# Gate logits of a Trainium2 kernel's last stage: GpSimd's products and sums in halves in place of TensorE's product of four columns

## Chip, cores and metric

One core of one Trainium2 chip runs the whole program in one launch. The metric is the device time of a run in microseconds (us); for a kernel, the median over its runs. Engines are named PE (TensorE; PEld is its weight load), DVE (VectorE), ACT (ScalarE), POOL (GpSimd) and SP (SyncE, here only a DMA queue).

## What is computed

The reference has 128 graphs of 64 nodes with 128 features (8192 tokens) and runs four parts, each added to its input: a normalised graph convolution, attention with routed experts (top 2 of 8), a masked graph attention, and a last feed-forward part. The change lies in that last part. Cut to what matters:

```
x = x + _L1_gnn_ref(_layernorm(x), nodemask, adj, W)
x = x + _L1_ffn_ref(_layernorm(x), ...)

def _L1_ffn_ref(x, ...):
    all_out = _experts_mlp(x, eW1, eb1, eW2, eb2, eW3, eb3)     # four experts
    shared  = _shared_mlp(x, sW1, sb1, sW2, sb2, sW3, sb3)
    gates = softmax(x @ gW + gb)                                # gW is 128 x 4
    topv, topi = top_k(gates, 2)
    topw = softmax(topv)
    return shared + sum over the two of topw * all_out[topi]
```

The gate logits x @ gW + gb are four numbers for each token.

## The kernel before

The program has four stages one after the other; the last one, `last_round` (L1276 to L1750), holds both remaining parts. It treats the 8192 tokens as 16 groups g of 4 tiles of 128 tokens (GT = 4, G = 16). Tokens lie on the 128 partitions, so a group's activations are 128x512 (4 tiles of 128 features). All arithmetic except a few bf16 helpers is float32.

Each engine has its own `body(i, q)` in `last_round`, and `run` calls it for i = 0 to 20 through `pipeline` (L93): the first turns and the last five are written out, those between are a loop with four turns in its body. In turn i every engine works on several groups at different depth: group i-1 is picked together and normalised for the first time, i-2 gets its graph scores, i-3 its attention output (`av`) and second normalisation, i-4 its gates and the first layers of the experts, i-5 the experts' output layer. The order of work on each engine is the order written in its body; semaphores (`wait_ge`, and `need`, the same wait left out for counts of zero or less) tie the engines. There is no planner.

What the change touches and the argument follows, turn i:

- DVE (`vector`, L1388): `pick` of group i-1 (L1413, eight instructions of 128x128, each x + weight*got, with the tensors x and got in SBUF); then for i-3 the add of `av_ps` (L1499) and `moments` (L1475, L1481); for i-5 the two products e2g = e2 * wide_ps (L1508); for i-1 `moments` again; and then `gates` for i-4 (L1416 to L1470), a chain of 26 small instructions on 128x16 or 128x4, each waiting for the one before. It starts with L1432, which adds the bias to the logits that PE left in PSUM, and ends with L1469, which signals `gate_ok`. Between its steps `between` and `sums` put the score work of i-2 (L1519, L1521, L1530, L1533, L1546, L1548, L1550; 128x256) and the last add of i-5 (L1538).
- POOL (`gpsimd`, L1367): only `rsqrt`, four instructions on 128x4 (L1372, L1373, L1375 with the power, L1377), first for i-3 and then for i-1. Each needs DVE's `moments`.
- ACT (`scalar`, L1559): copies of PSUM results, both normalisations (L1568: z2 of group i-3 needs POOL's first four, z of i-1 its second four), the exponentials and the relus (L1564). Its order is z2 of i-3, the gates' exponential (L1602), z of i-1, the scores' exponential (L1613), then h1's relu and the experts' relus, then the copies of `gateT` (L1636) and, in the next turn, `attT` (L1578).
- PE (`tensor`, L1639): attention transposes, `av` (L1675), the gates spread to 128x512 (L1683), the transpose of z2 (L1689), the score weights (L1695), then **L1701**, the logits: four products of a 128x128 tile of z2T with the 128x4 gate weights into bank 5 of PSUM, which signal `gl_done`; the scores (L1708); the output layer of i-5 (L1717, L1719, L1720), which waits for e2g; the first layers of i-4 (L1726, L1644 with a wait for `gl_ok` ahead of the third, L1736, L1648); and last the transposes of the gates (L1745), which wait for `gate_ok`.

`c.w13` (L1785), the third stage's expert weights in SBUF, isn't read any more in the last stage.

Of the kernel before, what the change touches and what calls it, by code (L numbers as in the profile page):

```python
# [16 lines left out]
ALU = mybir.AluOpType  # L17
# [1258 lines left out]
def last_round(nc, c, ctx, sem_of):  # L1276
# [3 lines left out]
    def sb(name, shape, dt=F32):  # L1280
        return ctx.enter_context(nc.sbuf_tensor("e_" + name, shape, dt))
# [10 lines left out]
    e1 = sb("e1", [P, SE, GT * P]); e2 = sb("e2", [P, 2, GT * P]); e2g = sb("e2g", [P, 2, GT * P])  # L1292
    gl = sb("gl", [P, GT, SE]); ga = sb("ga", [P, GT, SE]); o1 = sb("o1", [P, GT, SE]); o2 = sb("o2", [P, GT, SE])
    gv = sb("gv", [P, GT, SE])
    v1 = sb("v1", [P, GT]); v2 = sb("v2", [P, GT]); km = sb("km", [P, GT]); gd = sb("gd", [P, GT])
    gw1 = sb("gw1", [P, GT]); gw2 = sb("gw2", [P, GT])
    gate = sb("gate", [P, GT, SE + 1]); rest = sb("rest", [P, GT, SE + 1])
# [13 lines left out]
    def tiles(bank):  # L1311
        return ps[:, bank, :].rearrange("p (t f) -> p t f", f=P)
# [1 line left out]

    wide_ps, h1_ps, h2_ps, gateT_ps = [ps[:, 0, :], ps[:, 1, :]], ps[:, 0, :], ps[:, 0, :], ps[:, 1, :]
    zT_ps, sim_ps = tiles(2), ps[:, 2, 0:GT * N].rearrange("p (t n) -> p t n", n=N)
    z2T_ps, wT_ps, gl_ps = tiles(3), ps[:, 4, :], ps[:, 5, 0:GT * SE].rearrange("p (t e) -> p t e", e=SE)
    out_ps, av_ps, attT_ps = tiles(6), tiles(7), ps[:, 7, 0:2 * P].rearrange("p (k f) -> p k f", f=P)
    e1_ps = [ps[:, 3, :], ps[:, 4, :], ps[:, 5, :], ps[:, 6, :]]
    e2_ps = [ps[:, 3, :], ps[:, 4, :]]  # L1320
# [1 line left out]
    def sem(name):  # L1322
        return sem_of("e_" + name)
# [13 lines left out]
    s.e1_done, s.e1_ok, s.e2_done, s.e2_ok = sem("e1_done"), sem("e1_ok"), sem("e2_done"), sem("e2_ok")  # L1337
    s.wide_done, s.e2g_ok, s.out_done, s.x2_ok = sem("wide_done"), sem("e2g_ok"), sem("out_done"), sem("x2_ok")
    s.chain, s.cleared = sem("chain"), sem("cleared")
    got_in = c.x_in  # L1340
    GOT = 16
    STEPS = 22

    def run(eng, body):
        pipeline(eng, body, LAG, unroll=U, lead=U - 1)
# [21 lines left out]
    def gpsimd(eng):  # L1367
        def rsqrt(g, k, stats, used, rstd_ok):
            eng.wait_ge(stats, 2 * g + 2)
            need(eng, used, g)  # L1370
            alone(eng, c.passed)
            eng.tensor_scalar(minus[:, k], mv[:, k, :, 0], -1.0, None, ALU.mult)  # L1372
            eng.tensor_scalar(var[:, k], mv[:, k, :, 1], 1.0, EPS, ALU.mult, ALU.add).then_inc(rstd_ok, 1)  # L1373
            eng.wait_ge(rstd_ok, 3 * g + 1)
            eng.tensor_tensor(rstd[:, k], var[:, k], c.minus_half[:, 0:GT], ALU.pow).then_inc(rstd_ok, 1)  # L1375
            eng.wait_ge(rstd_ok, 3 * g + 2)
            eng.tensor_tensor(shift[:, k], minus[:, k], rstd[:, k], ALU.mult).then_inc(rstd_ok, 1)  # L1377

        def body(i, q):
            g = i - 3  # L1380
            if live(g):
                rsqrt(g, 1, s.stats2, s.z2_ok, s.rstd2_ok)
            g = i - 1
            if live(g):
                rsqrt(g, 0, s.stats, s.z_ok, s.rstd_ok)
        run(eng, body)

    def vector(eng):  # L1388
        eng.memset(gate[:, :, SE:SE + 1], 1.0).then_inc(s.cleared, 1)
        eng.wait_ge(c.late_in, c.late_count)  # L1390
        eng.wait_ge(c.mask_ok, 3 * G)
        eng.tensor_copy(pair16[:], c.tab[:, T_PAIR:T_PAIR + 2 * P]).then_inc(s.cleared, 1)
        eng.tensor_copy(ident16[:], c.ident).then_inc(s.cleared, 1)
        eng.memset(parts[:], 0.0).then_inc(s.cleared, 1)
# [21 lines left out]
        def gates(g, softmax, between, sums):  # L1416

            base, count = g * STEPS, [0]

            def step(*instructions):  # L1420
                for m in instructions:
                    count[0] += 1
                    m.then_inc(s.chain, 1)
                between()
                eng.wait_ge(s.chain, base + count[0])

            def wide(a):
                return a[:].unsqueeze(2).broadcast_to([P, GT, SE])

            rev = c.tab[:, T_REV4:T_REV4 + SE].unsqueeze(1).broadcast_to([P, GT, SE])  # L1430
            eng.wait_ge(s.gl_done, g + 1)
            eng.tensor_tensor(gl[:], gl_ps, c.gate_b[:].unsqueeze(1).broadcast_to([P, GT, SE]), ALU.add).then_inc(s.gl_ok, 1)  # L1432
            eng.wait_ge(s.gl_ok, g + 1)
            count[0] += 1
            eng.tensor_reduce(v1[:], gl[:], AX, ALU.max).then_inc(s.chain, 1)
            eng.wait_ge(s.chain, base + count[0])
            eng.tensor_tensor(gl[:], gl[:], wide(v1), ALU.subtract).then_inc(s.gx_in, 1)
            softmax()
            eng.wait_ge(s.gx_ok, 2 * g + 1)
            step(eng.tensor_reduce(v2[:], gl[:], AX, ALU.add))  # L1440

            step(eng.reciprocal(v1[:], v2[:]))
            step(eng.tensor_tensor(gv[:], gl[:], wide(v1), ALU.mult))
            step(eng.tensor_tensor(ga[:], gv[:], wide(v1), ALU.is_equal))
            step(eng.tensor_tensor(ga[:], ga[:], rev, ALU.mult))
            step(eng.tensor_reduce(km[:], ga[:], AX, ALU.max))
            step(eng.tensor_tensor(o1[:], ga[:], wide(km), ALU.is_equal))
            step(eng.scalar_tensor_tensor(gv[:], o1[:], NEG, gv[:], ALU.mult, ALU.add))
            step(eng.tensor_reduce(v2[:], gv[:], AX, ALU.max))
            eng.tensor_tensor(gd[:], v2[:], v1[:], ALU.subtract).then_inc(s.gx_in, 1)  # L1450
            step(eng.tensor_tensor(ga[:], gv[:], wide(v2), ALU.is_equal))
            step(eng.tensor_tensor(ga[:], ga[:], rev, ALU.mult))
            step(eng.tensor_reduce(km[:], ga[:], AX, ALU.max))
            step(eng.tensor_tensor(o2[:], ga[:], wide(km), ALU.is_equal))

            sums()
            eng.wait_ge(s.gx_ok, 2 * g + 2)
            step(eng.tensor_scalar(gw1[:], gd[:], 1.0, None, ALU.add),
                 eng.tensor_tensor(o2[:], o2[:], wide(gd), ALU.mult))
            step(eng.reciprocal(gw2[:], gw1[:]),  # L1460
                 eng.tensor_tensor(o2[:], o2[:], o1[:], ALU.add))
            step(eng.tensor_tensor(gate[:, :, 0:SE], o2[:], wide(gw2), ALU.mult))
            need(eng, s.gateT_done, g)
            whole = gate[:].unsqueeze(2).broadcast_to([P, GT, 3, SE + 1])
            left = rest[:].unsqueeze(2).broadcast_to([P, GT, 3, SE + 1])
            step(eng.tensor_copy(part(0), whole))
            step(eng.tensor_tensor(rest[:], gate[:], part(0)[:, :, 0], ALU.subtract))
            step(eng.tensor_copy(part(1), left))
            eng.tensor_tensor(part(2), left, part(1), ALU.subtract).then_inc(s.gate_ok, 1)  # L1469
            assert count[0] == STEPS  # L1470
# [88 lines left out]
    def scalar(eng):  # L1559
        eng.preload_act_table_set("exp_and_others")  # L1560
        eng.wait_ge(s.cleared, 12)

        def relu(out, in_, bias):
            return eng.activation(out, in_, ACT.Relu, bias=bias)  # L1564
# [74 lines left out]
    def tensor(eng):  # L1639
# [6 lines left out]
        def expert2(g, k):  # L1646
# [2 lines left out]
                               start=True, stop=True)  # L1649
            m.then_inc(s.e2_done, 1)  # L1650

        def body(i, q):
            b = q % 2
            g = i - 3
# [37 lines left out]
            if live(g):  # L1692
                eng.wait_ge(s.zT_ok, g + 1)
                need(eng, s.e2_ok, 2 * g - 4)
                eng.matmul(wT_ps, c.gnn_w[:], zT[:].rearrange("p t f -> p (t f)"), start=True, stop=True).then_inc(s.wT_done, 1)  # L1695
            g = i - 4
            if live(g):
                eng.wait_ge(s.z2T_ok, g + 1)
                need(eng, s.e1_ok, 4 * g - 1)
                for t in range(GT):  # L1700
                    m = eng.matmul(gl_ps[:, t, :], z2T[:, t * P:t * P + P], c.gate_w[:], start=True, stop=True)  # L1701
                m.then_inc(s.gl_done, 1)
            g = i - 2
            if live(g):
                eng.wait_ge(s.wT_ok, g + 1)
# [15 lines left out]
                m.then_inc(s.out_done, 1)  # L1721
            g = i - 4
            if live(g):
                eng.wait_ge(s.z2T_ok, g + 1)
                need(eng, s.e2g_ok, 2 * g)
                eng.matmul(h1_ps, c.sW1[:], z2T[:], start=True, stop=True).then_inc(s.h1_done, 1)  # L1726
                expert1(g, 0)
                if isinstance(i, int):
                    need(eng, s.wT_ok, min(g + 3, G))
                else:  # L1730
                    eng.wait_ge(s.wT_ok, g + 3)
                expert1(g, 1)
                eng.wait_ge(s.gl_ok, g + 1)
                expert1(g, 2)
                eng.wait_ge(s.h1_ok, g + 1)
                eng.matmul(h2_ps, c.sW2[:], h1[:], start=True, stop=True).then_inc(s.h2_done, 1)  # L1736
                need(eng, s.x2_ok, g)
                expert1(g, 3)
                eng.wait_ge(s.e1_ok, 4 * g + 2)
                expert2(g, 0)  # L1740
                eng.wait_ge(s.e1_ok, 4 * g + 4)
                expert2(g, 1)
                eng.wait_ge(s.gate_ok, g + 1)
                for t in range(GT):
                    m = eng.matmul(gateT_ps[:, t * P:t * P + P], parts[:, t], ident16[:], start=True, stop=True)  # L1745
                m.then_inc(s.gateT_done, 1)
# [176 lines left out]
```

## Time and profile before

| | us |
|---|---|
| median of 3 runs | 1037.09 |
| lowest and highest | 1035.79, 1042.21 |
| profiled execution, its own time | 1041.75 |
| profiled execution, span | 1039.9 |
| mean granted clock of TensorE in it | 0.931 of full speed |

The profile is of one execution; times in its rows are from the start of its span. 1.85 us of the profiled execution lie around the span. Busy over the whole span: PE 858.1, PEld 716.0, DVE 720.8, ACT 586.4, POOL 457.7 us. The last stage's first instruction on data starts at 728.4 us and its last at 1036.5 us. In timelines "x8" counts records merged into one row; a float32 product has two records. In brackets stands how long the engine sat idle ahead of a row and what ended that.

### The profile page before, as it was taken

To read this page: it belongs to the slowest core of one execution; us is meant where nothing else is said; L and a number is where in the kernel's file an instruction comes from. 1 tells how busy PE (TensorE), PEld (TensorE's weight loads), DVE (VectorE), ACT (ScalarE), POOL (GpSimd) and SP (SyncE) were. 2 spreads that over 40 slices of the span, in tenths; PEclk is the share of its full clock that TensorE was granted. 3 is DMA by queue.
4 is the path that set the end of the run, shared out by engine and by line. 5 is a ranking of instruction groups with operands and counts; after the bars stand their busy time and mean duration, and the time that the engine had idled before them with its cause. 6 is when DMAs were issued, how large, how long until landed. Compare 5 with 4: busy or idle time off the path is not lost.

```text
span 1039.9 us, 27191 instructions
## 1 busy us (share of the span) xinstructions
PE 858.1 (83%) x8353; PEld 716.0 (69%) x8354; DVE 720.8 (69%) x2411; ACT 586.4 (56%) x1456; POOL 457.7 (44%) x610
## 2 busy tenths in 40 slices
PE   1988578878878850999999999997469999999997
PEld 1877467767777740899999999996236565656554
DVE  2677567778777554577777777776668787778753
ACT  1566457656667530555666565664266666666653
POOL 2466412667767576265656565554212121212100
PEclk9998899999899855899999999999579999999999
DMA  9700000011111012322422222222301211111000
GB/s 235 201 2 1 1 2 2 25 58 36 35 41 41 32 47 70 99 70 69 111 59 59 63 59 61 58 62 62 99 0 33 61 43 51 42 50 41 12 21 21
DMA packets 73585, 55.49 MB, mean 53 GB/s; under 512 B 26178, under 2 KB 67095, under 8 KB 73367
## 3 DMA queue, kind: packets, MB, share of 16 engines
q1 hardware_dynamic: 62167, 32.73, 12.2%
q0 software_dynamic: 8448, 17.45, 5.1%
q10 hardware_dynamic: 2880, 4.19, 1.5%
q8 instruction: 46, 0.75, 0.3%
q14 instruction: 44, 0.36, 0.1%
HBM read 31.65 MB, written 22.69 MB: 52 GB/s over the span
## 4 chain that ended last, share of the span: by engine, by line
PE 61%; DVE 13%; issue 8%; ACT 8%; POOL 6%; DMA 2%; SPq 1%; DVEq 0%; ACTq 0%; POOLq 0%
PE d_ps L1199 18%; PE d_ps L1207 9%; PE e_ps L1644 5%; POOL rows L833 4%; PE e_ps L1648 3%; PE e_ps L1719 3%; ACT b_h L893 2%; PE e_ps L1717 2%; PE d_ps L1190 2%; PE e_ps L1675 2%; PE b_ps L1033 2%; PE b_ps L1006 2%; PE b_ps L986 2%; DVE e_st L1475 1%; PE e_ps L1736 1%
## 5 line engine op out<-in xcount | busy, mean ns | idle before, releaser
L1199 PE MATMUL d_ps<-d_rT,d_ws 128*128 128x128 f32 x1632 | 208.1, 278 | 0.2
L1199 PEld LDWEIGHTS d_ps<-d_rT,d_ws 128*128 128x128 f32 x1632 | 195.4, 194 | 2.7 <-DVE d_hid L1269 2.5
L1120 POOL DMA_INDIRECT rows<-d_y,d_home x136 | 133.0, 978 | 136.8 <-DVE d_home L1256 103.4
L833 POOL DMA_INDIRECT rows<-b_flat,b_slot x128 | 125.5, 980 | 37.8 <-issue 37.8
L1207 PE MATMUL d_ps<-w,d_hid 128*128 x816 | 113.4, 275 | 0.5 <-DVE d_hid L1269 0.5
L1265 DVE SCALAR_TENSOR_TENSOR d_u<-d_th,d_ps 128x384 f32<-128x384 f32 x136 | 75.4, 554 | 48.0 <-ACT d_th L1237 47.6
L1372 POOL TENSOR_SCALAR e_minus<-e_mv 128x4 f32<-128x4 f32 x32 | 7.5, 233 | 220.7 <-DVE e_mv L1481 218.7
L1224 ACT ACTIVATE d_y<-d_ps 128x128 f32<-128x128 f32 x136 | 37.7, 277 | 115.3 <-PE d_ps L1207 115.3
L1207 PEld LDWEIGHTS d_ps<-w,d_hid 128*128 128x128 f32 x816 | 102.1, 192 | 0.7 <-issue 0.7
L1568 ACT ACTIVATE e_z<-x,e_shift,e_rstd 128x128 f32 (+1 forms) x128 | 52.7, 482 | 59.5 <-POOL e_shift L1377 59.5
L1269 DVE SCALAR_TENSOR_TENSOR d_hid<-d_u,d_ps 128x384 f32<-128x384 f32 x136 | 75.3, 554 | 6.5 <-PE d_ps L1199 0.5
L1564 ACT ACTIVATE e_e<-e_ps,cols 128x512 f32<-128x512 f32 x96 | 64.2, 682 | 12.3 <-PE e_ps L1648 9.1
L1237 ACT ACTIVATE d_th<-d_ps 128x384 f32<-128x384 f32 x136 | 66.7, 490 | 2.9 <-PE d_ps L1199 1.5
L1231 ACT ACTIVATE d_ws<-w 128x341 f32 x136 | 66.5, 489 | 0.0
L1190 PE MATMUL d_ps<-tab,d_rows 128*128 128x128 f32 x136 | 38.5, 283 | 32.3 <-DMA d_rows<-rows 29.3
L1229 ACT ACTIVATE d_rT<-d_ps,cols 128x128 f32<-128x128 f32 x136 | 49.3, 362 | 21.7 <-PE d_ps L1190 21.7
L1644 PE MATMUL e_ps<-e_z2T,eW 128*128 128x512 f32 x128 | 60.8, 597 | 0.0
L1256 DVE SCALAR_TENSOR_TENSOR d_home<-d_rows,which 128x1 int32<-128x1 f32 x136 | 29.9, 220 | 32.6 <-PE d_ps L1190 30.9
L1260 DVE COPY d_ws<-w 128x341 f32 x136 | 49.4, 364 | 0.9
L1644 PEld LDWEIGHTS e_ps<-e_z2T,eW 128*128 128x128 f32 x128 | 24.3, 190 | 30.6 <-issue 30.6
L1190 PEld LDWEIGHTS d_ps<-tab,d_rows 128*128 128x128 f32 x136 | 19.7, 145 | 35.6 <-DMA d_rows<-rows 29.7
L1413 DVE SCALAR_TENSOR_TENSOR x<-e_got,weight,x 128x128 f32<-128x128 f32 (+1 forms) x128 | 36.4, 347 | 11.1 <-DMA e_got<-rows 6.2
(280 smaller groups left out, 2044.6 us busy)
## 6 DMA issues: line engine op xcount, KB each, us to landing
d_rows<-rows SPq DMA_DIRECT2D x136, 65.0 KB, 1.8
e_got<-rows SPq DMA_DIRECT2D x16, 512.0 KB, 3.9
out<-x SPq DMA_DIRECT2D x16, 256.0 KB, 2.4
w<-in_w SPq DMA_DIRECT2D x1, 2728.0 KB
rows<-d_y,d_home POOLq DMA_INDIRECT x136
rows<-b_flat,b_slot POOLq DMA_INDIRECT x128, 2.4
masked<-in_nodemask SPq DMA_DIRECT2D x16, 128.0 KB
adj<-in_adj SPq DMA_DIRECT2D x8, 128.0 KB, 8.6
```

The costliest lines, as they stand in the source:

```text
L833: eng.indirect_dma_start(c.routed, bass.IndirectOffsetOnAxis(ap=slot[:, par, k, t:t + 1], axis=0), flat[:, par, t, :], None).then_inc(scat ...
L1120: eng.indirect_dma_start(c.dram["rows"], bass.IndirectOffsetOnAxis(ap=home[:, g % (2 * U):g % (2 * U) + 1], axis=0), y[:, q, :], None).the ...
L1190: eng.transpose(rT_ps[1 - b], rows[:, (q - 1) % U, 0:D], c.ident[:]).then_inc(s.rT_done, 1)
L1199: m = eng.matmul(out[:, cols], ws[:, b, k, cols], rT[:, b], start=True, stop=True)
L1207: m = eng.matmul(y_ps[1 - b], hid[:, 1 - b, n * P:n * P + P], c.w2[:, bass.ds(e, 1), n, :].rearrange("p a f -> p (a f)"), start=(n == 0), ...
L1231: eng.activation(ws[:, 1 - b, 0, 0:HID], c.w13[:, bass.ds(e, 1), 0, :].rearrange("p a h -> p (a h)"), ACT.Copy)\
L1237: eng.activation(th[:, b], a_ps[b], ACT.Tanh, scale=0.5).then_inc(s.th_ok, 1)
L1265: eng.scalar_tensor_tensor(u[:, b], th[:, b], 1.0, a_ps[b], ALU.add, ALU.mult).then_inc(s.u_ok, 1)
L1269: eng.scalar_tensor_tensor(hid[:, b], u[:, b], 0.5, b_ps[b], ALU.mult, ALU.mult).then_inc(s.hid_ok, 1)
L1564: return eng.activation(out, in_, ACT.Relu, bias=bias)
L1568: m = eng.activation(out[:, t, :], c.x[:, bass.ds(g * GT + t, 1), :].rearrange("p a f -> p (a f)"), ACT.Identity, scale=rstd[:, k, t:t + 1 ...
L1644: eng.matmul(e1_ps[e], c.eW1[:, e, :], z2T[:], start=True, stop=True).then_inc(s.e1_done, 1)
```

## The change

The four products on PE go. Instead the gate weights are laid out once along the free axis, the same on all partitions (`gwb`, 128 x 4 x 128): DVE writes each weight column 128 times into `prod`, PE transposes the four blocks into bank 5, ACT copies them to `gwb`, and POOL, ACT and PE wait for their part of this through the semaphore `gw` ahead of their first turn. `prod` (128 x 4 x 4 x 128) lies in the memory of `c.w13`. Then in each turn, behind its two `rsqrt`, POOL multiplies each tile of z2 of group i-3 with all four weight rows (four instructions of 128x512) and adds halves three times (128x1024, 128x512, 128x256 elements), so that 16 partial sums for each token and gate stay. In the next turn DVE sums these 16 with a reduction of 128x256 to 128x16 and adds the bias from SBUF with one more instruction. On PE the wait for `gl_ok` goes, and the wait for `e1_ok` moves from the logits to ahead of h1.

```diff
+    gwb = sb("gwb", [P, SE, D])
+    prod = c.w13[:].rearrange("p a b h -> p (a b h)")[:, 0:GT * SE * D].rearrange("p (t e f) -> p t e f", t=GT, e=SE)
...
     def gpsimd(eng):
...
+        eng.wait_ge(s.gw, 3)
         def body(i, q):
...
+            g = i - 3
+            if live(g):
+                eng.wait_ge(s.z2_ok, g + 1)
+                need(eng, s.gl_ok, 2 * g - 1)
+                for t in range(GT):
+                    m = eng.tensor_tensor(prod[:, t], z2[:, (q - 3) % 2, t, :].unsqueeze(1).broadcast_to([P, SE, D]), gwb[:], ALU.mult)
+                m.then_inc(s.halved, 1)
+                for n in range(3):
+                    half = D >> n + 1
+                    eng.wait_ge(s.halved, 3 * g + n + 1)
+                    m = eng.tensor_tensor(prod[:, :, :, 0:half], prod[:, :, :, 0:half], prod[:, :, :, half:2 * half], ALU.add)
+                    m.then_inc(s.halved if n < 2 else s.gl_done, 1)
...
     def vector(eng):
...
+        eng.tensor_copy(prod[:, 0], c.gate_w[:].unsqueeze(2).broadcast_to([D, SE, P])).then_inc(s.gw, 1)
...
             eng.wait_ge(s.gl_done, g + 1)
-            eng.tensor_tensor(gl[:], gl_ps, c.gate_b[:].unsqueeze(1).broadcast_to([P, GT, SE]), ALU.add).then_inc(s.gl_ok, 1)
-            eng.wait_ge(s.gl_ok, g + 1)
+            eng.tensor_reduce(gl[:].rearrange("p t e -> p (t e)"), prod[:, :, :, 0:D >> 3].rearrange("p t e f -> p (t e) f"), AX, ALU.add)\
+               .then_inc(s.gl_ok, 1)
+            eng.wait_ge(s.gl_ok, 2 * g + 1)
+            eng.tensor_tensor(gl[:], gl[:], c.gate_b[:].unsqueeze(1).broadcast_to([P, GT, SE]), ALU.add).then_inc(s.gl_ok, 1)
+            eng.wait_ge(s.gl_ok, 2 * g + 2)
...
     def scalar(eng):
...
+        eng.wait_ge(s.gw, 2)
+        eng.activation(gwb[:], gwb_ps, ACT.Copy).then_inc(s.gw, 1)
...
     def tensor(eng):
...
+        eng.wait_ge(s.gw, 1)
+        for e in range(SE):
+            m = eng.transpose(gwb_ps[:, e, :], prod[:, 0, e, :], c.ident[:])
+        m.then_inc(s.gw, 1)
...
-                eng.wait_ge(s.z2T_ok, g + 1)
-                need(eng, s.e1_ok, 4 * g - 1)
-                for t in range(GT):
-                    m = eng.matmul(gl_ps[:, t, :], z2T[:, t * P:t * P + P], c.gate_w[:], start=True, stop=True)
-                m.then_inc(s.gl_done, 1)
...
+                need(eng, s.e1_ok, 4 * g - 1)
                 eng.wait_ge(s.z2T_ok, g + 1)
                 need(eng, s.e2g_ok, 2 * g)
                 eng.matmul(h1_ps, c.sW1[:], z2T[:], start=True, stop=True).then_inc(s.h1_done, 1)
...
-                eng.wait_ge(s.gl_ok, g + 1)
                 expert1(g, 2)
```

## Rows read from the trace of the kernel before

**Rows 1.** Windows, one turn: us, busy (records) of each engine, clock, DMA share.

```profile
862.35:879.01 16.66, 15.94 (x107) 9.83 (x107) 13.46 (x61) 11.15 (x25) 3.31 (x8) 1.00 0.15 48
```

**Rows 2.** Chain that ended last, the same turn: start us, us, what.

```profile
862.35 1.10 PE e_ps L1675 x16
...
866.23 0.69 DVE e_e2g L1508
```

**Rows 3.** Timeline of PE, the same turn.

```profile
865.18 1.05 PE L1701 MATMUL e_ps<-gate_w,e_z2T 128*128 128x4 f32 x8
...
866.16 0.73 PE L1708 MATMUL e_ps<-e_zT,e_wT 128*64 128x64 f32 x16
...
877.30 0.40 PE L1745 MATMUL e_ps<-e_ident,e_parts 128*128 128x128 bf16 x4
```

**Rows 4.** Chain that ended last, the last group's turn.

```profile
1018.67 1.05 PE e_ps L1701 x8
```

**Rows 5.** Timeline of DVE, start and end of the gates' chain.

```profile
868.23 0.14 DVE L1432 TENSOR_TENSOR e_gl<-e_ps,gate_b 128x16 f32<-128x16 f32 x1
...
875.88 0.23 DVE L1469 TENSOR_TENSOR e_parts<-e_rest,e_parts 128x60 bf16<-128x60 f32 x1
```

**Rows 6.** Groups by form on DVE, last stage: busy us, mean ns.

```profile
L1530 DVE TENSOR_REDUCE e_top<-e_sim 128x4 f32<-128x256 f32 x13 | 5.3, 411 | 0.0
```

**Rows 7.** Timeline of the last stage's start: DVE's first work on data.

```profile
728.44 2.31 DVE L1413 SCALAR_TENSOR_TENSOR x<-e_got,weight,x 128x128 f32<-128x128 f32 x8 [6.23 <-DMA e_got<-rows]
```

**Rows 8.** Groups by form on POOL, whole span.

```profile
L294 POOL TENSOR_TENSOR x<-x,a_lg 128x512 f32<-128x512 f32 x16 | 20.4, 1274 | 9.0 <-DVE a_lg L264 9.0
...
L1130 POOL TENSOR_TENSOR adj<-adj,masked 128x256 f32<-128x256 f32 x16 | 11.7, 731 | 1.3
```

**Rows 9.** Timeline of POOL and ACT around POOL's idle stretch.

```profile
867.99 1.65 ACT L1568 ACTIVATE e_z<-x,e_shift,e_rstd 128x128 f32 x4 [2.07 <-POOL e_shift L1377]
...
870.21 0.20 POOL L1377 TENSOR_TENSOR e_shift<-e_minus,e_rstd 128x4 f32<-128x4 f32 x1
...
882.64 0.23 POOL L1372 TENSOR_SCALAR e_minus<-e_mv 128x4 f32<-128x4 f32 x1 [12.23 <-DVE e_mv L1481]
```

**Rows 10.** Timeline, picks beside POOL; and L1372's durations, ns least/median/most.

```profile
732.23 2.28 DVE L1413 SCALAR_TENSOR_TENSOR x<-e_got,weight,x 128x128 f32<-128x128 f32 x8
732.51 0.39 POOL L1372 TENSOR_SCALAR e_minus<-e_mv 128x4 f32<-128x4 f32 x1 [9.46 <-DVE e_mv L1481]
...
L1372 POOL TENSOR_SCALAR e_minus<-e_mv x32: 227/228/392, 732.5 to 1002.6; 128x4 f32<-128x4 f32 x32
```

**Rows 11.** Timeline, third stage: DVE's copy beside two kinds of POOL instruction.

```profile
706.92 1.18 POOL L1128 TENSOR_SCALAR masked<-masked 128x256 f32<-128x256 int32 x1
...
707.52 0.34 DVE L1260 COPY d_ws<-w 128x341 f32 x1
...
711.21 0.96 POOL L1120 DMA_INDIRECT rows<-d_y,d_home  x1 [0.30 <-issue]
...
711.75 0.56 DVE L1260 COPY d_ws<-w 128x341 f32 x1
```

**Rows 12.** Timeline, last stage: DVE's two-tensor add inside POOL's power.

```profile
869.10 1.04 POOL L1375 TENSOR_TENSOR e_rstd<-e_var,minus_half 128x4 f32<-128x4 f32 x1
...
869.36 0.43 DVE L1521 TENSOR_TENSOR e_sim<-e_sim,masked 128x256 f32<-128x256 f32 x1
```

**Rows 13.** Timeline, window and chain: PE's clock behind its waits.

```profile
901.87 0.48 PE L1717 MATMUL e_ps<-sW,e_h 128*128 128x128 f32 x2 [1.56 <-DVE e_e2g L1508]
...
903.00:904.00 1.00, 1.00 (x7) 1.00 (x6) 0.90 (x7) 1.00 (x3) 0.50 (x3) 0.50 0.00 0
...
747.53 1.93 PE e_ps L1675 x16
```

**Rows 14.** Timeline of DVE, the steps between which POOL would work.

```profile
870.82 0.17 DVE L1444 TENSOR_TENSOR e_ga<-e_gv,e_v 128x16 f32<-128x16 f32 x1
...
871.32 0.68 DVE L1538 TENSOR_TENSOR x<-e_ps,x 128x512 f32 x1
```

More of the change, by code:

```diff
@@ L1316, in last_round @@
     zT_ps, sim_ps = tiles(2), ps[:, 2, 0:GT * N].rearrange("p (t n) -> p t n", n=N)
-    z2T_ps, wT_ps, gl_ps = tiles(3), ps[:, 4, :], ps[:, 5, 0:GT * SE].rearrange("p (t e) -> p t e", e=SE)
+    z2T_ps, wT_ps, gwb_ps = tiles(3), ps[:, 4, :], tiles(5)
     out_ps, av_ps, attT_ps = tiles(6), tiles(7), ps[:, 7, 0:2 * P].rearrange("p (k f) -> p k f", f=P)
@@ L1339, in last_round @@
     s.chain, s.cleared = sem("chain"), sem("cleared")
+    s.gw, s.halved = sem("gw"), sem("halved")
     got_in = c.x_in
@@ L1695, in body @@
                 eng.matmul(wT_ps, c.gnn_w[:], zT[:].rearrange("p t f -> p (t f)"), start=True, stop=True).then_inc(s.wT_done, 1)
-            g = i - 4
-            if live(g):
-                eng.wait_ge(s.z2T_ok, g + 1)
-                need(eng, s.e1_ok, 4 * g - 1)
-                for t in range(GT):
-                    m = eng.matmul(gl_ps[:, t, :], z2T[:, t * P:t * P + P], c.gate_w[:], start=True, stop=True)
-                m.then_inc(s.gl_done, 1)
             g = i - 2
```

## The prediction

> **What bounds the kernel now.** The windows come first: a steady turn of the last stage takes 16.66 us, with PE busy for 15.94 at full clock, DVE for 13.46, ACT for 11.15 and POOL for 3.31 [rows 1]. PE looks like the bound, and POOL has room. The chain that ended last says it more finely. It runs over PE from the output layer to the experts, but behind the attention output it leaves PE: L1675 ends at 863.45, and from there DVE's add, moments and two e2g products lead to 866.92 (866.23 + 0.69), when PE may start the output layer [rows 2]. The logits L1701 lie inside that stretch, at 865.18, and the scores L1708 behind them end at 866.89 [rows 3]. So PE reaches its wait 0.03 us ahead of DVE: two paths of equal length, and what is cut from PE alone there buys nothing.
>
> **What goes.** Sixteen times 1.05 us of PE [rows 3], 16.8 us in all. In a steady turn it is hidden behind DVE's 866.92, so it is worth 0, and PE idles about 1 us more. In the last group's turn L1701 stands on the chain itself [rows 4], with nothing of DVE behind which to hide: there 1 us is gained (I take 0.9). The wait for `gl_ok` ahead of the third expert was met by 868.4, before any expert starts: 0.
>
> **The prologue.** One DVE copy of 128x512, four transposes, one ACT copy, and three waits. DVE stands idle for 6.23 us until 728.44 for the first rows, and POOL and ACT get their first work behind that [rows 7, 10]. At under 1 us a piece, 3 us in a row, this is hidden: 0, and 3 us if it weren't. No DMA is added or moved, so SP's queue stays as it is; on POOL no DMA stands in this stage.
>
> **What DVE gets.** The bias add of 0.14 becomes a reduction over 256 elements, 0.41 by the nearest row, and a small add of 0.17, with 0.03 between them: 0.47 us more at the head of the gates' chain [rows 5, 6, 14]. That chain ends at 876.11 and PE asks for it at 877.30 [rows 3, 5], so 1.15 us of delay are free (with 0.04 for the signal). Alone, the 0.47 costs 0.
>
> **What POOL gets.** L294 takes 1.274 us for 512 elements with two tensors read, L1130 0.731 for 256 [rows 8]: 2.1 ns an element and 0.19 fixed. The products are 4 x 1.27, the sums 2.34, 1.27 and 0.73: 9.4 us, with some 0.5 between them 9.9. They can start when the second `rsqrt` ends at 870.41, z2 having been there since 869.64, and POOL is wanted again at 882.64 [rows 9]. If POOL ran alone it would end at 880.3, with 2.3 us to spare, and the logits would be there 4.6 us before DVE asks for them at 868.23 + 16.66. Both queues behind it (the next `rsqrt`, hence ACT's normalisations) would see nothing.
>
> **But POOL doesn't run alone.** From 870.4 to 876.1 DVE walks through the gates' chain, mostly instructions with two tensors in SBUF, and then through eight picks of that kind. What the trace shows of the two together: beside the picks, POOL's L1372 took 0.39 us where 0.228 is the median of 32 [rows 10], so POOL waits for a two-tensor instruction of DVE. The other way round, a DVE copy begun inside POOL's DMA_INDIRECT took 0.56 us in place of 0.34, and ended just behind it (712.31 against 712.17) [rows 11]. Against that stand two rows: the same copy inside POOL's L1128 took its usual 0.34 [rows 11], and the two-tensor add L1521 inside POOL's power took 0.43, which is usual [rows 12]. But the power works on four elements, and L1128 takes 1.18 us for 256 elements of one tensor; neither asks memory for much. The new instructions read two values per 2.1 ns, without a pause, and no row shows such a one beside DVE. So the price of an overlap is bounded by 0 below and by full exclusion above. I take exclusion while POOL streams, since in both rows where either engine was moving data without pause the other waited.
>
> The Trainium skill (SBUF — State Buffer, "Who interferes with whom") speaks against this change: a DVE instruction with two inputs in SBUF and a GpSimd instruction that reads SBUF take the same port, and the one that comes second is blocked until the first ends. By that rule the turn grows as in the forecast; without it the time stays. Rows 10 agree with it, rows 12 don't hold for the whole instruction.
>
> **The sum.** POOL streams 3840 elements x 2.1 = 8.1 us per turn. Under it DVE can run only what takes at most one tensor from SBUF: L1538 (0.68), three small reductions (0.17 each), the sum and the reciprocal of the scores (0.41 and 0.17), together 1.8 us [rows 6, 14]. Its two-tensor steps slip in between POOL's instructions. So the gates' chain ends 8.1 - 1.8 = 6.3 later, 6.8 with the 0.47, and PE waits 6.8 - 1.15 = 5.6 us at L1745. Behind it come the attention transposes and L1675, so the whole turn moves. A second term follows: after a PE wait of 1.56 us the granted clock was 0.50 (1.2 GHz, not 2.4) in a later window [rows 13]; L1675 took 1.93 us in such a stretch against 1.10 [rows 2, 13]. I add 1.0 us per turn for it and L1745. That is 6.6 us per turn. Turns 4 to 18 have both gates and products; I leave out turn 4, in the ramp. 14 x 6.6 = 92, less 0.9: **+91 us**. On the profiled execution's own 1041.75 that is 1133; this execution is 4.7 above the median of 1037.09, so the median should be near **1128**.
>
> Its own range: if POOL streams but DVE slips in two steps at each of seven boundaries and the clock holds, some 4 us per turn (+56, 1092); if whole instructions with their fixed parts are exclusive and only one step slips in, 7.6 and 1.5 for the clock (+127, 1163).
>
> **Rivals.**
> - *POOL alone gives way.* DVE's two-tensor steps stop POOL and aren't stopped. In the window these are 13 small steps (0.17 each), two of the scores (0.43 each) and eight picks (2.28 together), 5.3 us [rows 10, 12, 14]. POOL then needs 3.31 + 0.5 for `rsqrt`, 9.9 and 5.3: 19.0 us per turn, against 16.66, and becomes the bound: 2.3 per turn, +33, so 1070 in the median. For it: rows 10 and 12. Against it: rows 11. It decides once POOL's stretch exceeds 882.64 - 870.41 = 12.2 us.
> - *Not slower: no price for the overlap.* POOL ends at 880.3, and nothing waits. The end gains 0.9 and perhaps 0.03 per turn: 1036. For it: rows 11's and 12's undisturbed instructions. Against it: rows 10 and the copy of 0.56. It holds as long as the gates' chain is delayed by less than 1.15 us and POOL by less than 2.3.
> - *Faster.* For over 1% PE's 16.8 us would have to be worth 10. That needs DVE's path to e2g to be shorter than it is shown; 866.92 against 866.89 speaks against it in every turn alike.
>
> **Numbers.** Forecast 0.48, POOL alone gives way 0.27, no price 0.22, faster 0.03. About 1% (10 us) is what a measurement of this kernel tells from no change. Slower by over 1%: 0.48 + 0.27, and 0.01 of the third: 0.76; within 1%: 0.21; faster: 0.03. The range takes in all three cases but the upper end of the first: 1033 to 1150. The forecast's own range is 1092 to 1163.
>
> **What would show it.** In the profile of the changed kernel: a turn of 22 to 24 us in place of 16.66; POOL instructions of some 1.3 to 2.5 us from the second `rsqrt` on; DVE's small two-tensor steps stretched to over 1 us, or idle ahead of them, while the small reductions stay at 0.17; PE idle for some 5 us ahead of L1745, waiting for the gates; and a clock of 0.50 behind that wait. L1701's 1.05 us replaced by idle time ahead of L1717 shows the first part right. Wrong would be: DVE's steps undisturbed and POOL's stretch above 12 us (first rival), or both at their old lengths and a turn of 16.6 (second).

## The result and the profile after

| | before | after |
|---|---|---|
| median, lowest to highest, us | 1038.42, 1035.79 to 1042.21 (4 runs) | 1140.40, 1137.91 to 1143.47 (4 runs) |
| profiled execution, span | 1039.9 | 1138.8 |
| mean granted clock of TensorE | 0.931 | 0.901 |

The ratio is 1.098, with a 95% interval of 1.0935 to 1.1026: 102 us slower in the medians, 98.9 between the two spans. In the changed kernel's code L1706 is the attention output (L1675 before), L1433 the picks, L1452 and L1455 the reduction and the bias add, L1466 to L1492 the rest of the gates' chain, L1741 the output layer, L1669 and L1673 the experts' first layers, L1769 the transposes of the gates, L1398 and L1403 POOL's products and sums.

Windows of the changed kernel, with columns as in [rows 1]: a steady turn, from one L1706 to the next, and two microseconds near its end.

```profile
906.28:929.56 23.28, 17.27 (x98) 9.28 (x99) 20.66 (x63) 11.16 (x25) 12.86 (x15) 0.93 0.12 35
...
926.00:928.00 2.00, 2.00 (x6) 0.39 (x7) 1.83 (x10) 0.50 (x2) 0.00 (x0) 0.50 0.00 0
```

The turn has gone from 16.66 [rows 1] to 23.28 us. DVE is busy for 20.66 of it instead of 13.46, with 63 records in place of 61 (the change adds one instruction per turn; the other lies at the window's edge); so DVE's own instructions have become longer. POOL's busy time went from 3.31 to 12.86. The timeline of POOL and then that of DVE, in the same turn, show how the two stand:

```profile
914.31 5.24 POOL L1398 TENSOR_TENSOR w<-e_z,e_gwb 128x512 f32<-128x512 f32 x4
919.62 4.51 POOL L1403 TENSOR_TENSOR w<-w 128x1024 f32<-128x1024 f32 x3
```

```profile
912.17 0.39 DVE L1452 TENSOR_REDUCE e_gl<-w 128x16 f32<-128x256 f32 x1
912.59 0.18 DVE L1455 TENSOR_TENSOR e_gl<-e_gl,gate_b 128x16 f32<-128x16 f32 x1
...
914.75 0.89 DVE L1466 TENSOR_TENSOR e_gv<-e_gl,e_v 128x16 f32<-128x16 f32 x1
915.56 1.58 DVE L1556 TENSOR_TENSOR e_sim<-e_sim,e_top 128x256 f32<-128x256 f32 x1
917.06 1.26 DVE L1467 TENSOR_TENSOR e_ga<-e_gv,e_v 128x16 f32<-128x16 f32 x1
918.36 1.22 DVE L1468 TENSOR_TENSOR e_ga<-e_ga,tab 128x16 f32<-128x16 f32 x1
919.61 0.17 DVE L1469 TENSOR_REDUCE e_km<-e_ga 128x4 f32<-128x16 f32 x1
919.70 0.68 DVE L1561 TENSOR_TENSOR x<-e_ps,x 128x512 f32 x1
920.30 1.70 DVE L1470 TENSOR_TENSOR e_o<-e_ga,e_km 128x16 f32<-128x16 f32 x1
...
922.45 0.90 DVE L1473 TENSOR_TENSOR e_gd<-e_v 128x4 f32<-128x4 f32 x1
...
923.47 0.69 DVE L1475 TENSOR_TENSOR e_ga<-e_ga,tab 128x16 f32<-128x16 f32 x1
...
927.06 0.22 DVE L1492 TENSOR_TENSOR e_parts<-e_rest,e_parts 128x60 bf16<-128x60 f32 x1
```

POOL issues seven instructions, and seven DVE steps are stretched: six small ones that took 0.17 [rows 14] and one of the scores, L1556, where a step of its shape took 0.43 [rows 12]. The small ones end where a POOL instruction ends: L1468 at 919.58, when the four products are over (919.55), L1470 at 922.00, when the first sum is (919.62 + 2.35, its mean), L1475 at 924.16, when the last is (924.13). L1556 ends at 917.14, 0.3 us after the third product starts (916.82), and that product takes 1.47 us: there POOL gave way a little. Two-tensor steps that fall on a change from one POOL instruction to the next slip through: L1471 (0.18 us at 922.03) and L1474 (0.16 us at 923.27). The reduction L1469 and the add L1561, which reads one tensor from SBUF and one from PSUM, keep their 0.17 and 0.68 inside POOL's stretch. The seven take 8.24 us in place of 1.45, and with 0.45 for the reduction and the bias add the chain L1452 to L1492 takes 15.11 us, where L1432 to L1469 took 7.88 [rows 5].

PE's timeline in the same turn, and the rows of ACT's that explain it:

```profile
910.90 0.49 PE L1741 MATMUL e_ps<-sW,e_h 128*128 128x128 f32 x2 [0.27 <-DVE e_e2g L1531]
...
920.43 1.13 PE L1669 MATMUL e_ps<-e_z2T,eW 128*128 128x512 f32 x2 [1.09 <-DVE x L1561]
924.21 1.08 PE L1673 MATMUL e_ps<-e_e,eW 128*64 128x512 f32 x4 [2.65 <-ACT e_e L1589]
925.95 1.98 PE L1673 MATMUL e_ps<-e_e,eW 128*64 128x512 f32 x4 [0.65 <-ACT e_e L1589]
927.86 0.61 PE L1769 MATMUL e_ps<-e_ident,e_parts 128*128 128x128 bf16 x4
```

```profile
923.38 0.20 ACT L1648 ACTIVATE e_gd<-e_gd 128x4 f32<-128x4 f32 x1 [4.63 <-DVE e_gd L1473]
923.49 1.25 ACT L1589 ACTIVATE e_e<-e_ps,cols 128x512 f32<-128x512 f32 x2
```

PE loses 4.39 us (1.09 + 2.65 + 0.65) ahead of the experts, and nothing ahead of L1769. The experts' relus (L1589) stand in ACT's queue behind the gates' exponential (L1648), which itself waited 4.63 us for a step in the middle of DVE's chain. Then the last L1673 takes 1.98 us at the lower of the two clocks (0.50), so that L1769 starts 0.58 us after the gates are there (927.86 against 927.28).

So the turn can be taken apart with no remainder:

| from, to | before | after |
|---|---|---|
| attention output to start of the gates' chain | 5.88 | 5.89 |
| gates' chain | 7.88 | 15.11 |
| its end to the transposes of the gates | 1.19 | 0.58 |
| those to the next attention output | 1.71 | 1.70 |
| turn | 16.66 | 23.28 |

Over the span, by the starts of L1706 in PE's timeline (L1675 before): 2.2 us are there ahead of the stage's first attention output and 1.0 come in turn 3 (taken as spread between executions), 8.9 in turn 4 (27.07 us in place of 18.16), 83.2 in turns 5 to 17 (6.4 each: 23.35 on average in place of 16.95), and 3.7 from the last L1706 to the end; 98.9 in all, but for rounding.

### The profile page after: what moved, and what is told of

It is laid out like the page before. It is cut to its first block, busy times and chain, and to the rows that moved or that the text cites. A ratio compares the mean times of both kernels' runs of the same rounds, so it can differ in the third digit from the quotient of the medians.

```text
span 1138.8 us, 27092 instructions
## 1 busy us (share of the span) xinstructions
PE 884.9 (78%) x8229; PEld 712.0 (63%) x8230; DVE 834.8 (73%) x2428; ACT 587.3 (52%) x1457; POOL 611.4 (54%) x722
## 4 chain that ended last, share of the span: by engine, by line
PE 47%; DVE 27%; issue 9%; ACT 9%; POOL 4%; DMA 2%; SPq 1%; DVEq 1%; ACTq 0%; POOLq 0%
PE d_ps L1199 17%; PE d_ps L1207 8%; PE e_ps L1673 3%; DVE e_st L1498 2%; ACT b_h L893 2%; DVE e_o L1470 2%; PE b_ps L1033 2%; ACT e_e L1589 2%; PE b_ps L1006 2%; PE d_ps L1190 2%; DVE e_ga L1467 2%; DVE e_ga L1468 2%; PE b_ps L997 2%; PE e_ps L1706 2%; PE b_ps L986 2%
## 5 line engine op out<-in xcount | busy, mean ns | idle before, releaser
L1398 POOL TENSOR_TENSOR w<-e_z,e_gwb 128x512 f32<-128x512 f32 x64 | 83.4, 1339 | 3.7 <-ACT e_z L1593 3.7
L1673 PE MATMUL e_ps<-e_e,eW 128*64 128x512 f32 x128 | 52.2, 930 | 41.8 <-ACT e_e L1589 41.6
L1589 ACT ACTIVATE e_e<-e_ps,cols 128x512 f32<-128x512 f32 x96 | 63.2, 684 | 21.6 <-PE e_ps L1673 20.8
L1403 POOL TENSOR_TENSOR w<-w 128x1024 f32<-128x1024 f32 (+2 forms) x48 | 69.7, 1451 | 3.8
L1669 PE MATMUL e_ps<-e_z2T,eW 128*128 128x512 f32 x128 | 62.0, 607 | 11.8 <-DVE x L1561 11.8
L1673 PEld LDWEIGHTS e_ps<-e_e,eW 128*64 128x64 f32 x128 | 8.2, 176 | 74.4 <-ACT e_e L1589 73.7
```

Of the source, the lines that this page charges most:

```text
L1398: m = eng.tensor_tensor(prod[:, t], z2[:, (q - 3) % 2, t, :].unsqueeze(1).broadcast_to([P, SE, D]), gwb[:], ALU.mult)
L1403: m = eng.tensor_tensor(prod[:, :, :, 0:half], prod[:, :, :, 0:half], prod[:, :, :, half:2 * half], ALU.add)
L1673: m = eng.matmul(e2_ps[k][64 * j:64 * j + 64], c.eW2[:, 2 * k + j, :], e1[:, 2 * k + j], start=True, stop=True)
```

## The experiments

Ratios are to the kernel before, run on the same chip, with 95% intervals. The POOL work that is added to the kernel before runs in `c.w13`, and nothing waits for it; `flat` is `c.w13` as 128 rows, `prod`, `laid` (weight rows) and `iflat` (as int32) are parts of it.

**1. The change without POOL's work.** This kernel leaves the logits out; one POOL fill of a single element stands in for the seven instructions. Theory: the whole price is the collision. Rival: the reduction, the prologue or PE's new order has a share.

```diff
-                for t in range(GT):
-                    m = eng.tensor_tensor(prod[:, t], z2[...], gwb[:], ALU.mult)
...
+                alone(eng, c.passed)
+                eng.memset(prod[:, 0, 0, 0:1], 0.0).then_inc(s.gl_done, 1)
```

> The changed kernel without GpSimd's four products and three sums (one memset of one element stands in for them, so the logits are left out); everything else of the change stays: prologue, the reduction and the bias add on DVE, no logits on PE. Exclusion theory: the whole loss comes from GpSimd's streams, so the time falls from 1140 to that of the kernel before within 0.5%, 1033 to 1040 us, and a steady turn is 16.6 to 16.7 us. Rival, the parts cost in themselves (0.47 us more in the gates' chain, or PE idling without the logits lowers its clock): above 1045 us. Rival, PE's 16.8 us were worth something: below 1030.

Measured: 1038.92 us (10 runs), ratio 1.0007 (0.9981 to 1.0032). Its windows:

```profile
861.86:878.52 16.66, 14.89 (x98) 8.85 (x99) 13.85 (x62) 11.14 (x25) 3.38 (x9) 1.00 0.16 49
```

PE is busy for 1.05 us less than in [rows 1], DVE for 0.39 more, and the turn is the same 16.66. All that the change does beside POOL's seven instructions, the removed PE work included, comes to nothing that can be measured.

**2. The kernel before, with POOL's work beside it.** The reverse: nothing is changed but that POOL makes the same seven instructions each turn.

```diff
+                eng.wait_ge(s.z2_ok, g + 1)
+                for t in range(GT):
+                    m = eng.tensor_tensor(prod[:, t], flat[:, 2560:2688].unsqueeze(1).broadcast_to([P, SE, D]), laid, ALU.mult)
...
+                    m = eng.tensor_tensor(prod[:, :, :, 0:half], prod[:, :, :, 0:half], prod[:, :, :, half:2 * half], ALU.add)
```

> The kernel before, logits still on PE, with the same four products and three sums on GpSimd added behind its second rsqrt, on data that nobody waits for. Exclusion theory: DVE's two-tensor steps are blocked as in the changed kernel although no engine waits for GpSimd's result, so +85 to +105 us, 1125 to 1145, turn near 23 us. Rival, the loss comes from waiting for the logits (gl_done late, or the longer chain): about 1038. Rival, GpSimd alone gives way: turn near 19, 1070.

Measured: 1129.61 us (2 runs), ratio 1.0887 (1.084 to 1.0933). Groups by form of DVE, with busy us and mean ns behind the bar:

```profile
L1468 DVE TENSOR_TENSOR e_gd<-e_v 128x4 f32<-128x4 f32 x16 | 30.3, 1895 | 0.5
...
L1470 DVE TENSOR_TENSOR e_ga<-e_ga,tab 128x16 f32<-128x16 f32 x16 | 18.7, 1167 | 0.6
...
L1462 DVE TENSOR_TENSOR e_ga<-e_gv,e_v 128x16 f32<-128x16 f32 x15 | 17.5, 1166 | 0.1
```

These steps on 4 or 16 elements per partition take 1.1 to 1.9 us on average, with none of their data touched by POOL. It is the engines' simultaneous work, not a dependence. The changed kernel is about 10 us above this one (0.0093 of the ratio). The trace accounts for most of that: start and end of the gates' chain on DVE, and PE's transposes of the gates behind it, in a turn of 22.04 us:

```profile
839.80 0.14 DVE L1450 TENSOR_TENSOR e_gl<-e_ps,gate_b 128x16 f32<-128x16 f32 x1
854.27 0.23 DVE L1487 TENSOR_TENSOR e_parts<-e_rest,e_parts 128x60 bf16<-128x60 f32 x1
854.55 0.40 PE L1763 MATMUL e_ps<-e_ident,e_parts 128*128 128x128 bf16 x4 [0.48 <-DVE e_parts L1487]
```

The chain takes 14.70 us where the changed kernel's takes 15.11, and PE starts the transposes 0.05 us behind it, not 0.58. So about 0.4 us per turn lie in the chain, near the 0.45 of the reduction and the bias add, which experiment 1 hid and which stand in full on a chain that is now the bound; 0.5 us are PE's lateness at the lower clock. Turns 5 to 17 take 22.66 us on average here and 23.35 in the changed kernel, 9 us in all. Neither share was tried by itself.

**3. POOL only writes.** Five fills of 128x2112, some 9.3 us per turn, which read nothing.

```diff
+                for t in range(5):
+                    if t:
+                        eng.wait_ge(s.halved, 5 * g + t)
+                        alone(eng, c.passed)
+                    eng.memset(flat[:, 0:2112], 0.0).then_inc(s.halved, 1)
```

> The kernel before with five GpSimd memsets of 128x2112 per turn at the same place: some 9.4 us of GpSimd per turn that writes but reads nothing. If the exclusion is over reads from SBUF alone: 1035 to 1045 us, and DVE's small steps stay at 0.17. If any streaming GpSimd instruction shuts out DVE's two-tensor steps: 1110 to 1145.

Measured: 1094.61 us (2 runs), ratio 1.055 (1.0505 to 1.0594): neither of the two. The timelines of POOL and DVE say why.

```profile
878.75 1.86 POOL L1400 MEMSET w<- 128x2112 f32 x1 [0.15 <-POOL w L1400]
880.76 1.86 POOL L1400 MEMSET w<- 128x2112 f32 x1 [0.15 <-POOL w L1400]
```

```profile
874.38 0.17 DVE L1462 TENSOR_TENSOR e_o<-e_ga,e_km 128x16 f32<-128x16 f32 x1
...
876.91 1.71 DVE L1473 TENSOR_SCALAR e_gw<-e_gd 128x4 f32<-128x4 f32 x1
876.98 1.64 DVE L1474 TENSOR_TENSOR e_o<-e_o,e_gd 128x16 f32<-128x16 f32 x1
...
879.16 1.50 DVE L1481 CAST e_parts<-e_gate 128x60 bf16<-128x60 f32 x1
880.70 0.18 DVE L1482 TENSOR_TENSOR e_rest<-e_gate,e_parts 128x20 f32<-128x20 f32 x1
880.91 1.77 DVE L1483 CAST e_parts<-e_rest 128x60 bf16<-128x60 f32 x1
```

The two-tensor steps (L1462, L1482) keep their 0.17 and 0.18 inside a fill. Other steps are stopped: both casts and a `tensor_scalar` (L1473, mean 1499 ns), again until the end of POOL's instruction (880.66 against 880.61; 882.68 against 882.62). One two-tensor step, L1474, is long too (mean 1438 ns). It is issued 0.07 us behind L1473 and ends with it, so it seems to queue behind the held step; the trace doesn't tell that from being held itself, but no other two-tensor step of the chain is stretched. In the changed kernel the casts, at 926.37 and 926.81, come when POOL is done, and take 0.20. So there are two separate exclusions: POOL's reads against DVE's second tensor, POOL's writes against casts and `tensor_scalar`. Part of the 5.5% is also the clock: PE's attention output takes 1.97 us here in 13 of the 16 turns, where 1.09 was usual. The Trainium skill (SBUF — State Buffer, "Who interferes with whom") has this split: two read and two write ports on VectorE, one of each shared with GpSimd; a VectorE instruction with two SBUF inputs contends with a GpSimd instruction that reads SBUF and not with one that only writes; `copy`, `cast` and `tensor_scalar` can take the shared pair. Experiments 2 and 3 agree with it.

**4. POOL reads one tensor.** Five `tensor_scalar` of 128x2048, float32.

```diff
+                    eng.tensor_scalar(flat[:, 2048:4096], flat[:, 0:2048], -1.0, 1.0, ALU.mult, ALU.add).then_inc(s.halved, 1)
```

> The kernel before with five GpSimd tensor_scalar of 128x2048 float32 per turn at the same place, 9.5 us that reads one tensor, one value per 0.82 ns. Exclusion over reads: DVE's two-tensor steps blocked for up to 1.9 us each, 1120 to 1150 us. If only instructions with two tensors on both engines collide: 1035 to 1045.

Measured: 1146.04 us (2 runs), ratio 1.1045 (1.0992 to 1.1098). Groups by form:

```profile
L1469 DVE TENSOR_TENSOR e_o<-e_ga,e_km 128x16 f32<-128x16 f32 x16 | 23.7, 1482 | 0.5
L1465 DVE TENSOR_TENSOR e_gd<-e_v 128x4 f32<-128x4 f32 x15 | 22.9, 1530 | 0.5
```

One tensor read is enough for the exclusion; a POOL form that reads half as much would not have saved the change. That the time lies above experiment 2's is in part the clock: in 9 of the turns 5 to 17 the attention output takes 1.87 to 1.97 us, in experiment 2 in 2 of them. The rest is a gates' chain of 15.34 us on average against 14.82.

**5. POOL busy as long, but reading slowly.** Eight `tensor_scalar` of 128x256 from int32.

```diff
+                for t in range(8):
+                    m = eng.tensor_scalar(flat[:, 2048 + 256 * t:2304 + 256 * t], iflat[:, 0:256], 0.0, 0.0, ALU.is_equal, ALU.is_equal)
```

> The kernel before with eight GpSimd tensor_scalar per turn that read 128x256 int32, the kind of L1128 in the third stage, beside which DVE's copy took its usual time: 8 x 1.18 = 9.4 us, 3.9 ns for each value. If an instruction shuts DVE out for its whole length: DVE's two-tensor steps over 0.5 us, 1120 to 1150 us. If it shuts DVE out only while it moves data without pause (the reason given in the prediction): DVE's steps near 0.17, 1035 to 1045.

Measured: 1041.10 us (8 runs), ratio 1.0013 (0.9983 to 1.0044). Timelines of POOL and DVE:

```profile
867.78 8.49 POOL L1397 TENSOR_SCALAR w<-w 128x256 f32<-128x256 int32 x8
```

```profile
868.46 0.16 DVE L1457 TENSOR_TENSOR e_ga<-e_gv,e_v 128x16 f32<-128x16 f32 x1
868.66 0.17 DVE L1458 TENSOR_TENSOR e_ga<-e_ga,tab 128x16 f32<-128x16 f32 x1
...
872.08 0.36 DVE L1471 TENSOR_SCALAR e_gw<-e_gd 128x4 f32<-128x4 f32 x1
```

POOL is busy for 8.49 us of the same stretch, one value per 4.1 ns (8.49 / 2048), and DVE's steps keep their length but for a few tenths in places (L1471 takes 302 ns on average, 163 before). The length of the overlap costs nothing in itself. Rate and type were changed together here, so that the slow reading decides, and not int32, isn't shown by this run alone; the power of [rows 12], a float32 instruction of 1.04 us on four elements, held nothing either. The Trainium skill (SBUF — State Buffer, "Who interferes with whom") calls the shared pair an exclusive lock, held for the whole instruction; here that is not seen, and neither is it in [rows 12].

**6. Half of the dose.** The four products without the sums.

```diff
+                for t in range(GT):
+                    m = eng.tensor_tensor(prod[:, t], flat[:, 2560:2688].unsqueeze(1).broadcast_to([P, SE, D]), laid, ALU.mult)
+                m.then_inc(s.halved, 1)
```

> The kernel before with only the four products of 128x512 per turn on GpSimd, no sums: 4 x 512 x 2.1 = 4.3 us of stream. By the prediction's own sum: 4.3 less 0.85 of one-tensor steps beneath, less 1.15 free, plus 1.0 for the clock, 3.3 us per turn, +40 to +50, so 1080 to 1090. Rival, the wait isn't proportional to the stream but comes from the long sums: under 1055.

Measured: 1079.10 us (2 runs), ratio 1.0381 (1.0338 to 1.0424), just below the 1080 to 1090 expected. DVE's timeline:

```profile
904.64 1.28 DVE L1456 TENSOR_TENSOR e_gv<-e_gl,e_v 128x16 f32<-128x16 f32 x1
905.85 0.41 DVE L1546 TENSOR_TENSOR e_sim<-e_sim,e_top 128x256 f32<-128x256 f32 x1
906.18 1.24 DVE L1457 TENSOR_TENSOR e_ga<-e_gv,e_v 128x16 f32<-128x16 f32 x1
907.46 1.19 DVE L1458 TENSOR_TENSOR e_ga<-e_ga,tab 128x16 f32<-128x16 f32 x1
```

The chain grows by 3.53 us (902.49 to 913.90) and the turn by 2.55 (896.59 to 915.80): the difference, 0.98, is the free 1.15 less 0.17 lost behind it. The same free 1.15 stands in the changed kernel's table above as 1.19 less 0.04. The attention output stays at 1.09 us, so the 1.0 for the clock in the expected sum isn't there. 5.2 us of POOL work lengthen the chain by 3.5, and 9.8 by 6.8: about 0.7 us for each us of POOL work in both doses, less the slack.

**7. The work moved behind the gates.** If the gates' chain can't bear POOL, let POOL start when it has ended.

```diff
+                need(eng, s.gate_ok, g)
                 for t in range(GT):
```

> The changed kernel with one more wait on GpSimd: its products start only when the gates' chain of the group ahead has ended (gate_ok). Exclusion theory: the collision moves to the eight picks, which have two tensors in SBUF as well; they take 8 to 10 us in place of 2.3 and av's add follows late, turn 22 to 24 us, 1125 to 1150. Rival, the loss hangs on the gates' chain alone: turn under 19 us, below 1080.

Measured: 1133.26 us (2 runs), ratio 1.0902 (1.0846 to 1.0958). Timelines of DVE and PE:

```profile
918.76 4.25 DVE L1434 SCALAR_TENSOR_TENSOR x<-e_got,weight,x 128x128 f32 x4
923.17 5.70 DVE L1434 SCALAR_TENSOR_TENSOR x<-e_got,weight,x 128x128 f32 x4 [0.15 <-DVE x L1434]
```

```profile
932.26 0.80 PE L1742 MATMUL e_ps<-sW,e_h 128*128 128x128 f32 x2 [5.23 <-DVE e_e2g L1532]
```

The gates' steps are back at 0.17, and the eight picks take 9.95 us instead of 2.28 [rows 10]. Now PE waits at the output layer. The price moves with the work; in these two places it is about the same.

**8. The clock.** Three products whose results nobody reads keep PE busy while it waits for ACT.

```diff
+                for t in range(3):
+                    eng.matmul(ps[:, 1, :], c.sW1[:], z2T[:], start=True, stop=True)
                 eng.wait_ge(s.e1_ok, 4 * g + 2)
                 expert2(g, 0)
```

> The changed kernel with three products of 128x512 into an unused bank ahead of the experts' second layer (L1673), in the 2.65 us for which PE stands idle there. If the lower clock behind the wait costs what the prediction put down, 1.0 us per turn, the time falls by 10 to 15 us, to 1125 to 1130, and the windows behind the wait show a clock of 1.00. Rival, the clock costs nothing on the chain: 1138 or more.

Measured: 1132.56 us (2 runs), ratio 1.0895 (1.0845 to 1.0945), against 1.098 for the change. A turn in its windows, and PE's timeline at that turn's end:

```profile
900.46:922.62 22.16, 18.27 (x104) 9.90 (x105) 20.31 (x63) 11.19 (x25) 12.93 (x15) 1.00 0.13 36
```

```profile
918.84 1.08 PE L1673 MATMUL e_ps<-e_e,eW 128*64 128x512 f32 x4 [0.66 <-ACT e_e L1589]
921.17 0.40 PE L1771 MATMUL e_ps<-e_ident,e_parts 128*128 128x128 bf16 x4 [1.25 <-DVE e_parts L1492]
```

The clock stays at 1.00, the second L1673 is back at 1.08, and the turn is 22.16: 5.5 us over the old one, now without a share of the clock. It is one of the shortest of its run: turns 5 to 17 take 22.65 us on average against the changed kernel's 23.35. Over the run the gain is 8 us, at the edge of what the two intervals tell apart. It was expected at 10 to 15, so it fell short.

**9. The exponential behind the relus.** Theory: PE's wait at the experts only passes on the delay of the gates' chain. Rival: ACT's order is itself a cause.

```diff
-                eng.wait_ge(s.gx_in, 2 * g + 2)
-                eng.activation(gd[:], gd[:], ACT.Exp).then_inc(s.gx_ok, 1)
...
                 relu(h2[:], h2_ps, c.sb2).then_inc(s.h2_ok, 1)
+                eng.wait_ge(s.gx_in, 2 * g + 2)
+                eng.activation(gd[:], gd[:], ACT.Exp).then_inc(s.gx_ok, 1)
```

> The changed kernel, with the gates' exponential on ACT moved behind h2's relu, so that the experts' relus no longer queue behind it. In the changed kernel PE waits 1.1 and 2.65 us at the experts' first layers for x2 and for these relus, and not ahead of the transposes of the gates, where the prediction put the wait. If the gates' chain on DVE is what is late (the relus only pass its delay on), the wait moves to the transposes of the gates, some 3 to 4 us in one piece, and the time hardly changes: 1130 to 1142 us, a turn of 22.8 to 23.4 us. If ACT's order is itself the cause of the longer turn, the turn falls by the 2.65 + 0.65 us of those waits or a large part of them: below 1115 us.

Measured: 1142.81 us (4 runs), ratio 1.0983 (1.0949 to 1.1016). PE's timeline:

```profile
919.88 1.08 PE L1673 MATMUL e_ps<-e_e,eW 128*64 128x512 f32 x4
922.61 1.08 PE L1673 MATMUL e_ps<-e_e,eW 128*64 128x512 f32 x4 [1.66 <-ACT e_e L1589]
925.75 0.60 PE L1769 MATMUL e_ps<-e_ident,e_parts 128*128 128x128 bf16 x4 [2.06 <-DVE e_parts L1492]
...
927.56 1.97 PE L1706 MATMUL e_ps<-e_z,e_attT 64*64 64x128 f32 x16
```

The first L1673 no longer waits, 2.06 us of idle time have moved ahead of the transposes, where PE now waits for the gates themselves, and the time is the changed kernel's (1142.81, just above the 1130 to 1142 expected; the rival needed under 1115). ACT's order is no cause of the longer turn. The wait did not move as one piece, as expected: two relus still stand behind the exponential (1.66). And the turn is 23.77, not the 22.8 to 23.4 expected, since the low clock now falls on L1706 (1.97 against 1.09).

No version made here beats the kernel before.

## Why the prediction was right, and where it wasn't

The forecast mechanism, exclusion while POOL streams, is the one that runs; 1128 was forecast and 1140 measured. That the 6.6 us per turn fits the turn shown (6.62) so closely is luck: the collision came out 0.4 larger and the clock 0.5 smaller than forecast. Step by step:

- *Removing L1701 is worth 0 in steady turns.* Held. The output layer still starts on DVE's e2g, with 0.27 us of idle ahead of it, and experiment 1 has the old turn. The 0.9 at the end is too small to be shown.
- *The prologue, the wait for `gl_ok` and DVE's 0.47 cost 0.* Held by experiment 1; the two instructions took 0.45 more than the old one (912.17 to 912.80, against 0.18).
- *POOL needs 9.9 us.* It took 9.82 (914.31 to 924.13), beside DVE. POOL hardly gave way: over 64 products the mean is 1339 ns, the shortest 1272.
- *The collision delays the chain by 6.8 with the 0.47.* Measured 7.23: 6.8 of exclusion where 6.3 was taken. The prediction counted only POOL's streaming, 2.1 ns an element, as exclusive; the stretched steps end with POOL's instructions, fixed part included, and the seven last 9.75 us together. And of the 1.8 us that it put beneath POOL's stream, the 0.6 of the scores' sum and reciprocal came when POOL had ended (924.60 and 925.06 against 924.13).
- *PE waits 5.6 us at L1745.* The place was wrong. ACT's order, the gates' exponential ahead of the relus, stands in the description of the kernel before, and the prediction did not follow it: a step in the middle of DVE's chain holds the exponential, that holds the relus, and PE stands 4.39 us at the experts and not at all at L1769. Experiment 9 shows that the place hardly matters for the time: the same chain is late by either way.
- *The clock adds 1.0.* Too much: in the turn shown 0.54 us are left of it (0.58 - 0.04), because L1673 alone runs at 0.50 and part of that is hidden before the gates come. Experiment 8 gives back 8 us over the run, and 0.70 per turn in its trace (22.65 against 23.35): besides that gap PE's work between the gates and the next attention output is quicker there. The 1.0 was put down for the work behind a wait at L1745, and that wait didn't come.
- *14 turns of 6.6.* The 13 turns 5 to 17 gave 6.4 each, 83.2. Turn 4, "in the ramp", was taken at 0 and cost 8.9: the term most off. DVE's timeline in it:

```profile
761.94 7.13 DVE L1433 SCALAR_TENSOR_TENSOR x<-e_got,weight,x 128x128 f32<-128x128 f32 x8
...
780.87 2.18 DVE L1470 TENSOR_TENSOR e_o<-e_ga,e_km 128x16 f32<-128x16 f32 x1
```

  In the ramp no gates' chain is there yet, so the picks follow earlier and meet the first group's products (7.13 us against 2.31 [rows 7]); the second group's products then meet the first gates in the same turn, whose chain takes 15.85 us against 8.64 before. Turn 18 and the drain, forecast at 6.6 - 0.9, gave 3.7.
- *Rivals.* "POOL alone gives way" falls by the 1339 ns and by DVE's steps; "no price" by experiments 1 and 2; "faster" by experiment 1, where PE's 1.05 us less left the turn at 16.66. What spoke for no price, [rows 11] and [rows 12], were slow instructions, and experiment 5 shows that such a one does cost nothing. The prediction's reading of these rows held, as far as experiment 5 tells rate from type.

## What to carry to other kernels

GpSimd's idle time is not free time: the float32 elementwise instructions there stopped VectorE's two-tensor instructions until they ended. Where VectorE's chain of small steps lay beside them, 9.8 us of GpSimd work lengthened it by 6.8, about 0.7 of its duration, less what slack the chain had (1.15). Look at what the other engine runs in the stretch where the work would fall, row by row, and in the ramp too, where the neighbours are others. And cutting a piece from one engine is worth nothing while a second path of the same length ends at the same wait.

## What the runs showed of the hardware

- POOL's instruction beside DVE's two-tensor step: the step lasts until POOL's instruction ends (0.7 to 2.0 us where 0.17 is usual); POOL loses 0.07 us on average (1339 ns for a product, the shortest 1272). In the turn shown seven POOL instructions held seven steps, one each.
- A POOL fill leaves two-tensor steps alone (0.17; but 1.44 for the one right behind a held step) and holds casts (1.40 and 1.57 us on average) and `tensor_scalar` (1.50) in their place. This was not foreseen.
- The same engine busy for as long with int32 input, one value per 4.1 ns, holds neither for its length (302 ns at most on average; ratio 1.0013). Where between 0.9 (1906 ns for 2048 elements, experiment 4) and 4.1 ns per value the exclusion ends, and whether the type plays a part, was not tried.
- Behind PE's idle times of 2.65 and 0.65 us its granted clock was 0.50 (1.2 instead of 2.4 GHz) in the stretch from 926 to 928 us; with PE kept busy in the first of these gaps it stayed at 1.00 through the turn.
